# Mixture-of-experts phases: gate rows spread by DMA, a down product of split operands, three gate banks

### What is the reference?

```python
x = x + 0.5 * _L0_ffn_ref(_layernorm(x), ...)      # MoE, twice in all
x = x + _L0_attn_ref(_layernorm(x), ...)
...
logits = x_flat @ router_w                          # in _L0_ffn_ref, 8 experts
scores = softmax(logits)
_, sel = top_k(scores + expert_bias, 2)
top_scores = take_along_axis(scores, sel)
for e in range(8):
    y_e = (silu(x @ w1[e]) * (x @ w3[e])) @ w2[e]   # kept where e was selected
out = sum over the two of top_scores * y_e  +  (silu(x @ sw1) * (x @ sw3)) @ sw2
```

### What does the change do?

- The gate rows: `gT` (now one batch, 8 rows, in fp32) is stored to DRAM and read back by four DMAs a batch, each of which spreads two rows over 128 partitions, into the memory of the tree weights `tin`. The 64 `sel` matmuls are gone, and three of the router's small VectorE operations.
- The down product: `down` is split in two parts, and so is the hidden tile (`hidden_high` on ScalarE, `hidden_low` on GpSimd); three fp32r matmuls take the place of the fp32 one, issued `LAG` = 3 steps behind their expert.
- Gate products go round three banks; a routed expert's silu is written back into its bank, and the multiplication by the gate row reads it there.
- Router, residual and layernorm work sits at other steps, the router earlier in its batch.
- The tree and mixture weights are split in 11 pieces, high part on ScalarE and low part on GpSimd, among the steps of the second MoE phase; the large `up` load now comes ahead of the second batch of x.

```diff
-        down = sb("down_s", [P, NX, P])
+        down_hi = sb("down_hi", [P, NX, P], F32R)
+        down_lo = sb("down_lo", [P, NX, P], F32R)
...
-        node_hi = [KS[:, i, :] for i in range(4)]
-        node_lo = [KS[:, 4 + i, :] for i in range(4)]
+        tout_hi, tout_lo = (t[:, 0:4, :].rearrange("p a (c d) -> p (a c) d", c=4) for t in (QS, KS))
+        node_hi, node_lo = ([t[:, 4 + i, :] for i in range(4)] for t in (KS, QS))
+
+        gates = [tin[:, e % 2, (e // 2) * L:(e // 2 + 1) * L].bitcast(F32) for e in range(NE)]
         vpad = v_aug[:].rearrange("p t h e -> p (t h e)")[:, 0:L + 2 * PADV]
         ln2 = ck_x[:].rearrange("p (c d) -> p c d", c=TT)
 
         q_rows, k_rows = (nc.dram_tensor(k + "_rows", (2, 2, DH + DR, NH, L), F32, kind="Internal").ap() for k in "qk")
+
+        g_rows = nc.dram_tensor("g_rows", (2, NB, NE, L), F32, kind="Internal").ap()
 
         bank = ctx.enter_context(nc.psum_tensor("bank", [P, 8, L], F32))
         psO, psT, psR, psG = 4, 5, 6, 7
         psH = psG
+        GATE_BANKS = 0, 1, psG
 
...
             sp.dma_start(raw[:, UP_A], d["up"][:, UP_A]).then_inc(s_up[0], 16)
-            load_x(1)
+            sp.dma_start(raw[:, UP_B], d["up"][:, UP_B]).then_inc(s_up[1], 16)
             sp.dma_start(before[:].rearrange("p a b -> p (a b)"), d["before"]).then_inc(s_moe, 16)
             sp.dma_start(ebias[:], d["ebias"]).then_inc(s_moe, 16)
-            sp.dma_start(sel_raw, d["sel"]).then_inc(s_moe, 16)
-            sp.dma_start(raw[:, UP_B], d["up"][:, UP_B]).then_inc(s_up[1], 16)
-            sp.dma_start(down[:].rearrange("p a b -> p (a b)"), d["down"]).then_inc(s_down, 16)
+            load_x(1)
...
+            def gates_out(m, b):
+
+                n, sM = NB * m + b, S[f"moe{m}"]
+                sp.wait_ge(sM["gT"], b + 1)
+                sp.dma_start(g_rows[m, b], gT[0:NE, :]).then_inc(s_g, 16)
+                sp.wait_ge(s_g, 16 * (n + 1))
+                for k in range(NE // 2):
+                    if b:
+                        sp.wait_ge(sM["sg"], NE * (b - 1) + 2 * k + 2)
+                    elif m:
+                        sp.wait_ge(S["moe0"]["sg"], NE * NB)
+                    rows = g_rows[m, b, 2 * k:2 * k + 2].unsqueeze(0).to_broadcast([P, 2, L])
+                    sp.dma_start(tin[:, :, k * L:(k + 1) * L].bitcast(F32), rows).then_inc(s_G[k], 16)
+
+            gates_out(0, 0)
             sp.wait_ge(w_ready["up"], 2)
             sp.dma_start(attw_raw, d["attw"]).then_inc(s_raw["attw"], 16)
+            gates_out(0, 1)
+            gates_out(0, 2)
+            gates_out(0, 3)
 
...
             if n_phases > 2:
+                gates_out(1, 0)
                 sp.wait_ge(x_new, 2 * NB)
                 sp.dma_start(tout.rearrange("p a b -> p (a b)"), d["tout"]).then_inc(s_tout, 16)
-                sp.dma_start(raw[:, 0:NCH * P], d["tin"]).then_inc(s_raw["tin"], 16)
-                sp.wait_ge(w_ready["tin"], 1)
                 sp.dma_start(raw[:, 0:10 * P], d["mixw"]).then_inc(s_raw["mixw"], 16)
+                gates_out(1, 1)
+                gates_out(1, 2)
+                sp.wait_ge(w_ready["tout"], PIECES["tout"])
+                sp.dma_start(tin_raw, d["tin"]).then_inc(s_raw["tin"], 16)
+                gates_out(1, 3)
             base = NB * (n_phases - 1)
...
+            def weights_low(name, k):
+
+                pool.wait_ge(w_hi[name], k + 1)
+                hi, lo, src = weight_pieces(name, k)
+                nc.gpsimd.tensor_tensor(lo, src, hi.bitcast(F32), ALU.subtract).then_inc(w_ready[name], 1)
...
+                    def hidden_low(b, i):
+                        j = NX * b + i
+                        pool.wait_ge(s["h_hi"], j + 1)
+                        pool.wait_ge(s["down"], at_least(j - LAG + 1))
+                        nc.gpsimd.tensor_tensor(node_lo[j % LAG], h_s[:, j % 4, :], node_hi[j % LAG].bitcast(F32), ALU.subtract).then_inc(s["h_lo"], 1)
+
+                    def body(b, last, renorm):
+                        first = b == 0
...
+                                    rotated(0)
+                                if b == NB - 1 and i == 3:
+                                    rotated_low(0)
+                                if b == NB - 1 and i == 7:
+                                    rotated(1)
+                            elif last and i in (4, 6, 8):
+                                weights_low("tin", i // 2 - 2)
+                            elif b < 3 and i in (1, 4, 7) and 3 * b + i // 3 < 7:
+                                k = 3 * b + i // 3
+                                weights_low(*(("tout", k) if k < 4 else ("mixw", k - 4)))
+                            hidden_low(b, i)
+                    if p == 0:
+                        rstd_of(1)
+                        pool.wait_ge(s["ghl"], 1)
+                        weights_low("down", 0)
+                    over_batches(p, body)
...
-                copy(gT[:, bass.ds(b * L, L)], bank[:, bk, :]).then_inc(sM["gT"], 1)
+                act.wait_ge(s_g, 16 * (b + (NB if sM is S["moe1"] else 0)))
+                copy(gT[:], bank[:, bk, :]).then_inc(sM["gT"], 1)
+
+            def weights_high(name, k):
+                act.wait_ge(*{"down": (s_down, 16), "tin": (s_raw["tin"], 16), "tout": (s_tout, 16), "mixw": (s_raw["mixw"], 16)}[name])
+                if name == "tin":
+                    act.wait_ge(S["moe1"]["sg"], NE * (NB - 1) + 2 * k + 2)
+                hi, lo, src = weight_pieces(name, k)
+                copy(hi, src).then_inc(w_hi[name], 1)
 
...
+                    def hidden_high(b, i):
+                        if i < 0:
+                            if b == 0:
+                                return
+                            b, i = b - 1, NX - 1
+                        j = NX * b + i
+                        act.wait_ge(s["h"], j + 1)
+                        act.wait_ge(s["down"], at_least(j - LAG + 1))
+                        copy(node_hi[j % LAG], h_s[:, j % 4, :]).then_inc(s["h_hi"], 1)
+
                     def body(b, last, renorm):
                         first = b == 0
-                        tail_copy(p, b)
+                        r0 = 2 if first and p == 0 else 0
                         for i in range(NX):
-                            act.wait_ge(s["gate_ps"], NX * b + i + 1)
-                            act.wait_ge(s["h"], NX * b + max(i - 1, 0))
-                            nc.scalar.activation(act_s[:, i % 2, :], bank[:, i % 2, :], ACT.Silu).then_inc(s["silu"], 1)
-                            if first and i == 0:
-                                if p == 0:
-                                    weights_T(s, 0)
-                                    up_high(1, UP_B)
+                            j = NX * b + i
+                            act.wait_ge(s["gate_ps"], j + 1)
+                            if i == 0:
+                                act.wait_ge(s["h"], at_least(j - 3))
+
+                            g_ps = bank[:, GATE_BANKS[j % 3], :]
+                            nc.scalar.activation(g_ps if i else act_s[:, j % 4, :], g_ps, ACT.Silu).then_inc(s["silu"], 1)
+                            hidden_high(b, i - 1)
+                            if i == LAG - 1 and not (first and p == A + 1):
...
+                            if first and i == 0 and p == 0:
+                                weights_T(s, 0)
...
+                            if p > 0 and last and i in (3, 5, 7):
+                                weights_high("tin", i // 2 - 1)
+                            if p > 0 and b < 3 and i in (0, 3, 6) and 3 * b + i // 3 < 7:
+                                k = 3 * b + i // 3
+                                weights_high(*(("tout", k) if k < 4 else ("mixw", k - 4)))
                     if p == 0:
...
                 step(V.tensor_reduce(rt[:, 5], rcmp[:, 0], AX.X, ALU.add))
-                step(V.scalar_tensor_tensor(rt[:, 6], rt[:, 5], 2.0, rt[:, 3], ALU.is_lt, ALU.mult))
-                step(V.tensor_copy(g_hi[:], rt[:, 6]))
                 assert k[0] + 2 == KR
                 dve.wait_ge(sM["ghl_ps"], b)
-                V.tensor_copy(ghl[:, :, 0:NE], g_hi[:].bitcast(F32))
-                V.tensor_tensor(ghl[:, :, NE:2 * NE], rt[:, 6], g_hi[:].bitcast(F32), ALU.subtract).then_inc(sM["ghl"], 1)
...
+                                if i == 4:
+                                    x_low(2, 2)
+                            if i == 5:
...
-                            if first and p == 0 and i == 4:
-                                x_low(2, 2)
-                            if i == 4 and renorm:
...
-                                if i == 4:
+                                if i == r0 + 2:
                                     router_1(s, b + 1, psR)
-                                if i in (5, 6, 7):
-                                    router_2(s, b + 1, i - 5)
-                                if ahead and b == NB - 3 and i in (6, 8):
-                                    attw_low((i - 6) // 2)
...
```

(126 more changed lines are left out.)

125 lines of the change are left out of this document (41 added, 84 removed).

### What did one profiled run look like?

The page is one execution under the profiler, slowest core; times in us unless marked ns, Lnnn a source line. Parts: engine busy times, 40 slices in busy tenths (PEclk is TensorE's granted clock), DMA queues, the critical chain, the costliest instruction groups (busy, mean ns, idle before and its releaser), DMA issues. The chain is left out here.

```text
span 713.8 us, 9498 instructions
## 1 busy us (share of the span) xinstructions
PE 620.3 (87%) x2998; PEld 425.8 (60%) x3014; DVE 514.0 (72%) x1127; ACT 376.0 (53%) x567; POOL 249.2 (35%) x191
## 2 busy tenths in 40 slices
PE   3899999998998968599999697989797876799997
PEld 2567667544544535466766575666476664577774
DVE  4878667678868783878775767777558886866774
ACT  2434432767757742334423575757453434387884
POOL 2100011003220000702000765857523333578886
PEclk9999999699969998899999999999899887899999
DMA  8100006464627002100000000000000000000000
GB/s 271 34 1 1 0 1 158 122 122 115 141 68 152 12 1 119 37 0 1 1 0 1 1 1 0 1 0 1 0 1 2 0 1 0 1 0 16 16 15 16
DMA packets 12657, 25.56 MB, mean 36 GB/s; under 512 B 2240, under 2 KB 6976, under 8 KB 11200
## 3 DMA queue, kind: packets, MB, share of 16 engines
q1 hardware_dynamic: 12608, 24.96, 13.6%
HBM read 17.61 MB, written 7.34 MB: 35 GB/s over the span
## 5 line engine op out<-in xcount | busy, mean ns | idle before, releaser
L484 POOL TENSOR_TENSOR KS<-work,KS 128x512 fp32r<-128x512 f32 x128 | 164.5, 1310 | 90.8 <-ACT KS L507 85.1
L1061 DVE SCALAR_TENSOR_TENSOR work<-bank,limit_s,work 128x512 f32<-128x512 f32 x128 | 90.3, 747 | 55.5 <-issue 47.6
L394 POOL TENSOR_TENSOR rstd<-veps,mhalf 128x4 f32<-128x4 f32 x24 | 25.9, 1079 | 286.3 <-DVE veps L750 285.8
L507 ACT ACTIVATE KS<-work 128x512 fp32r<-128x512 f32 x128 | 80.3, 627 | 36.3 <-DVE work L1061 36.3
L674 ACT ACTIVATE work<-bank,tb_s 128x512 f32<-128x512 f32 x128 | 87.3, 683 | 15.4 <-PE bank L1108 15.2
L624 ACT ACTIVATE work<-bank 128x1024 f32<-128x1024 f32 x64 | 78.1, 1246 | 28.2 <-PE bank L1283 17.3
L577 ACT ACTIVATE work<-bank 128x512 f32<-128x512 f32 x72 | 43.0, 598 | 86.0 <-PE bank L1108 84.4
L1196 PE MATMUL bank<-work,down_s 128*128 128x512 f32 x144 | 76.5, 613 | 4.7 <-DVE work L953 4.2
L1106 PE MATMUL bank<-xhi,up_hi 128*128 128x512 f32 x144 | 72.4, 503 | 0.0
L950 DVE TENSOR_TENSOR work<-work,bank 128x512 f32<-128x512 f32 x64 | 43.9, 686 | 29.5 <-PE bank L1213 25.7
L1106 PE MATMUL bank<-xhi,tin_s 128*128 128x512 f32 x128 | 64.1, 501 | 1.0 <-DVE dec L1054 1.0
(11 more groups left out here) (144 smaller groups left out, 1176.7 us busy)
## 6 DMA issues: line engine op xcount, KB each, us to landing
QS<-q_rows SPq DMA_DIRECT2D x16, 192.0 KB
KS<-k_rows SPq DMA_DIRECT2D x16, 192.0 KB
q_rows<-mix_w SPq DMA_DIRECT2D x8, 256.0 KB, 2.5
k_rows<-mix_w SPq DMA_DIRECT2D x8, 256.0 KB, 2.2
QS<-q_rows SPq DMA_DIRECT2D x16, 96.0 KB
KS<-k_rows SPq DMA_DIRECT2D x16, 96.0 KB
X<-in_x SPq DMA_DIRECT2D x4, 256.0 KB, 6.3
work<-in_tout SPq DMA_DIRECT2D x1, 1024.0 KB, 4.8
```

The source lines that it names most:

```text
L484: nc.gpsimd.tensor_tensor(node_lo[i % 4], h_s[:, i % 4, :], node_hi[i % 4].bitcast(F32), ALU.subtract).then_inc(s["h_lo"], 1)
L507: return nc.scalar.activation(dst, src, ACT.Copy, **kw)
L1061: V.scalar_tensor_tensor(h_s[:, (i + c) % 4, :], bank[:, 6 + t % 2, :], limit[:, c:c + 1], act_s[:, (i + c) % 4, :], ALU.is_lt, ALU.mult). ...
```

### What were the times without the change?

| | |
|---|---|
| median of 3 runs | 723.03 us (717.69 to 736.31) |
| the profiled execution | 715.61 us, span 713.8 us |
| TensorE (PE) busy | 620.3 us, 87% of the span |
| VectorE (DVE) busy | 514.0 us, 72% |
| ScalarE (ACT) busy | 376.0 us, 53% |
| GpSimd (POOL) busy | 249.2 us, 35% |
| mean granted TensorE clock | 0.936 |

### What did the forecast say?

TensorE was taken to bound the MoE phases (busy 39.42 of 40 us). Terms -26 + 8 - 7 + 4 + 3 = -18 us gave 705 us, between 684 and 726; faster by over 2% with 0.57.

### What happened to the run time?

The kernel now needs 5.1% more time.

The changed kernel takes 758.51 us (median; 751.25 to 759.13) against 721.49 us of the kernel before: ratio 1.0509, 95% interval 1.0416 to 1.0602, slower. The profiled execution took 759.13 us, its span is 757.3 us, the mean granted clock 0.895 (0.936 before).

What follows compares the result with a forecast made beforehand.

Steps and rivals of the forecast that it cites:

- The step that failed: MoE steps: added ScalarE copies and GpSimd subtractions run beside the path, three steps ahead of use; no time charged.
- The saving on TensorE: MoE phases: a gated step loses 0.23 + 0.16 us, the shared one 0.16; about 26 us at most, 3.3 a batch.
- the sum: Whole kernel: -26 + 8 - 7 + 4 + 3 = -18 us.
- The 8 us taken back for VectorE: MoE phases: VectorE, 72% before, must reach about 83%, with lumps two up banks don't always cover; 8 us of saving lost.
- The rival: Most batches: late gate rows, and GpSimd's subtractions holding up VectorE's layernorm, 4 us a batch; about 738 us; slower 0.15.
- The gain at the entry to the second MoE phase: Layernorm operations slowed beside GpSimd's 4.6 us weight splits; smaller pieces should remove about 7 us.
- The two estimates for the entries: Start: gate rows' DRAM trip, later second x, more splitting, 4 us lost; second MoE phase: ScalarE awaits tree weights, 3 us.
- the 26 us that TensorE was to save: MoE phases: 64 x 0.39 + 8 x 0.16 us from spread matmuls dropped and down products split, at most.

### Why was the prediction wrong?

The forecast was 705 us, 18 us less than before, and between 684 and 726; the changed kernel took 758.51 us against 721.49, ratio 1.051.

**The main cause.** In each batch GpSimd was to compute layernorm's `rstd` behind a subtraction of the hidden tile that belonged to the expert steps, and TensorE was to transpose the normalised tokens one step before it could have them. Each engine took its instructions in the order of the program: GpSimd stood idle from 72.07 to 75.15 us with the input of `rstd` ready, because the subtraction ahead of it waited for a copy on ScalarE. That held up `rstd`, that VectorE, and that TensorE, with products behind the transposes that could have run. TensorE's wait for the normalised tokens rose from 15.2 to 38.1 us. With the two instructions moved by one step and nothing else changed, the kernel took 720.26 us (fastest execution 710.15, against 751.25), and the wait was 13.2 us. The two MoE phases, each taken from VectorE's first multiplication by an up product to its last, were 214.5 us long together before and 241.7 in the changed kernel; with the two moves they took 209.9. With the `rstd` move alone the fastest execution took 723.22 us, with the other alone 730.06: each gives more than half of what both give, and which is the larger isn't shown.

**The step that failed** is the sentence that the added copies and subtractions run beside the path, three steps ahead of their use, "and should stay off the path". Their result does have three steps of slack. But the prediction looked only at who uses the result, and not at what stands behind the instruction in GpSimd's order: `rstd`, which has hardly any. An engine that had been busy 1.01 of 40 us became one that was busy 18.21, and 55 of its 72 subtractions waited for their copy, 111.6 us in all. For the transposes, which the change had moved from the fifth to the eighth step of a batch, the prediction had no term of their own.

**The saving on TensorE was right as work, and only in part shown as time.** Three split matmuls take 0.70 us from start to start where the fp32 one took 0.85, and the 0.23 us of the spread matmul are gone. With the two moves and the subtractions left out, TensorE's work being that of the change, the kernel took 703.25 us, ratio 0.977. That this is close to the forecast doesn't prove the sum: in that kernel the two MoE phases took 195.0 us together, and with the fp32 product kept, which by 72 times 0.15 us costs TensorE about 11 us more, 196.9. So the phases hardly show the saving of the split product; the fastest executions of the two kernels are 8 us apart (694.98 and 703.36), and where that lies is open. The 8 us taken back for VectorE can't be checked by themselves; it was to reach about 83% and was busy 28.36 of 40 us in the changed kernel and 31.97 with the two moves.

**The rival was named half right.** The prediction's way to the slow side, priced at 738 us, had two parts. Late gate rows were not it: VectorE waited for them twice, 7.3 us in all, and with six of the eight trips left out the MoE phases took 241.0 us against 241.7. GpSimd's subtractions beside VectorE were a part: a router operation with two operands in SBUF took 1403 ns in the changed kernel and 424 ns without the subtractions. With the order put right, leaving them out still gives 17 us (720.26 to 703.25). How much of that is the holding up, and how much that every step's chain is longer by a subtraction, no run separates. With the subtractions given to VectorE instead, and two further changes of order, the kernel took 731.5 us (fastest 723.18): VectorE was then busy 34.89 of 40 us. What the rival left out is the order of instructions on GpSimd.

**The gain at the entry to the second MoE phase** did not come in the changed kernel: a single wait of 7.1 us for the normalised tokens became four in that phase, 16.6 us in all. With the two moves one of 1.1 us is left: most of the gain was there, and the order hid it. The two estimates for the entries were right: the ninth hidden tile of the first batch came at 49.76 us against 46.65, 3.1 us later where 4 were forecast, and ScalarE waited 3.1 us for the tree weights, once, where 3 were.

**The clock** had a part in the measured loss, and its cause is open. After TensorE had stood 3.41 us for the normalised tokens in the first phase, the granted clock was 0.50, the lower of its two levels, and four transposes took 1.11 us:

```profile
79.50:82.50 3.00, 2.96 (x9) 2.26 (x9) 1.26 (x2) 0.00 (x0) 0.00 (x0) 0.50 1.02 361
```

With the two moves the same four came without a wait, at full clock, and took 0.60 us. In the stretch between the MoE phases the mean granted clock was 0.89 before and 0.82 in the changed kernel, and the stretch took 152.4 and 161.8 us; with six gate trips left out it was 0.78 and 168.8 us, with the two moves 0.87 and 157.2. These 9.4 us are not explained by the order on GpSimd, and no run tells whether the change lowers the clock there or the profiled execution happened to have it low.

### What carries over to other kernels?

Before work is put on an idle engine, look at what stands behind it there: an instruction with much slack that waits makes late every instruction behind it that has none, and two places in the order were worth more here (32 us in the MoE phases) than the 26 us that TensorE was to save. On the engine that bounds the kernel, put an instruction that waits for a long chain across engines behind the work that could already run. Of the change, everything but the split product is worth keeping as a whole: with the two places moved, two further changes of order on VectorE and the fp32 down product kept, the kernel takes 707.6 us, ratio 0.981 (0.972 to 0.990). Which part of the rest (gate rows by DMA, gate banks, weights in smaller pieces) carries this, no run separates. The split product's subtractions found no place that paid on either engine tried.

### What did the runs show of the hardware?

VectorE operations whose operands are all in SBUF are held up by a GpSimd subtraction that reads SBUF: beside subtractions of 1.28 to 1.41 us a 128x256 operation with two inputs took 1403 ns instead of 424, and four `xn` operations 2.05 us instead of 1.11. An operation with one operand in a bank kept its 687 ns. The Trainium skill, SBUF — State Buffer, "Who interferes with whom", says that an instruction of VectorE with two SBUF inputs contends with one of GpSimd that reads SBUF, that the shared ports are an exclusive lock, and that an instruction with at most one SBUF input, outside the two-port modes, does not contend: for the operation with two inputs and for the one with an operand in a bank these runs agree. The `xn` operations have one tensor input and were held up too; whether they ran in a two-port mode no run shows.

The trip of the gate rows, 16 KB stored to DRAM and read back spread over 128 partitions, is not free but was mostly hidden here:

```profile
DVE work L1022 <- DMA tin_s<-g_rows: 7.3, 2, 4.3
```

VectorE waited for the rows in two places of the whole kernel, and with 12 of the 16 MB of these reads left out the two MoE phases took as long (241.0 us against 241.7).
